# Softmax's second half moved, x loaded as f32 and cast on VectorE, and output groups alternating with the next tile's second router half

### What does this kernel compute?

```python
x = x + attn(layernorm(x))     # qkv of rms-normed x; q, k normed over tokens; 8 heads of 16x16 softmax
x = x + ffn(layernorm(x))

def ffn(x):
    Q, K = x @ W_Q.T, x @ W_K.T
    fwd = branch(Q, K, V_fwd, W_fwd, U_fwd)
    inv = branch(Q @ W_inv.T, K @ W_inv.T, W_inv_exp, V_inv, U_inv)
    return (fwd + alpha * inv) @ W_O.T

def branch(Q, K, V, W, U):     # 8 experts of rank 64
    prod = (Q @ V) * cumsum(K @ W, axis=tokens)
    h = gelu(Q @ router_w1.T + b1)
    weights = softmax(h @ router_w2.T + b2 + expert_bias)
    return ((prod * weights) @ U + weights @ b) / arange(1, T + 1)
```

### Which lines change?

The softmax's second half moves from the third chunk of the running sums to the sixth (not in the last tile), and the transposes of its result from the seventh to the eighth. The spread weights of tile s-1 come before the projections of tile s+1 and end one chunk earlier. Each output group of tile s-1 now stands before one router group of the second branch. x of the first stage is loaded as f32 by SyncE's queue, into three buffers that lie over later weights; VectorE casts it to bf16 and ScalarE squares the f32. The weights U and WOT come in four pieces each, one after each landed tile of x, and WQ is asked for earlier.

```diff
@@ -95,15 +95,19 @@
     return ap_[:, c * w:(c + 1) * w]
 
 
+
+SPREAD_AT = [(0,), (1, 2), (3,), (4,), (5,), (6,), (7,), ()]
+
+
 def _vorder():
 
     order = []
     for s in range(NT):
         for k in range(NCH):
+            if s >= 1:
+                order += [(s - 1, "wr", w) for w in SPREAD_AT[k]]
             if s + 1 < NT:
                 order.append((s + 1, "proj", k))
-            if s >= 1:
-                order.append((s - 1, "wr", k))
         if s >= 1:
             order += [(s - 1, "out", k) for k in range(NCH)]
         for k in range(NCH):
@@ -146,8 +150,8 @@
 
     AhF = sb("AhF", [128, NCH * D], BF16)
     AhI = sb("AhI", [128, NCH * D], BF16)
-    AvF = sb("AvF", [128, NCH * KR], BF16)
-    AvI = sb("AvI", [128, NCH * KR], BF16)
+    AvFI = sb("AvFI", [128, 2 * NCH * KR], BF16)
+    AvF, AvI = AvFI[:, 0:NCH * KR], AvFI[:, NCH * KR:2 * NCH * KR]
     R1Tb = nc.alloc_sbuf_tensor("R1Tb", [128, NCH * D], BF16)
     Bfi = R1Tb.ap()
     R1Tb = R1Tb.ap()
@@ -218,14 +222,15 @@
     Mb = at("Mb", [128, NCH * D], BF16, 48 * KB)
     Cb = at("Cb", [128, NCH * KR], BF16, 48 * KB)
 
-    x16 = [at(f"x16_{i}", [128, NCH * TILE], BF16, (48 + 8 * i) * KB) for i in range(4)]
-    xsq = at("xsq", [128, NCH * TILE], BF16, 80 * KB)
-    wqc = at("wqc", [128, NCH * 384], BF16, 88 * KB)
-    wqf = at("wqf", [128, NCH * 384], F32, 36 * KB)
-    qk = [at(f"qk{i}", [128, 2 * TILE], BF16, (32 + 2 * i) * KB) for i in range(2)]
-    trs = [at(f"trs{i}", [128, 1024], BF16, (36 + 2 * i) * KB) for i in range(2)]
-    nsqj = at("nsqj", [128, TILE], BF16, 40 * KB)
-    ssb = [ssb0, at("ssb1", [128, TILE], F32, 42 * KB)]
+    xf = [AhF.bitcast(F32), AhI.bitcast(F32), AvFI.bitcast(F32)]
+    x16 = [at(f"x16_{i}", [128, NCH * TILE], BF16, (48 + 8 * i) * KB) for i in range(3)]
+    xsq = at("xsq", [128, NCH * TILE], BF16, 72 * KB)
+    wqf = at("wqf", [128, NCH * 384], F32, 32 * KB)
+    wqc = at("wqc", [128, NCH * 384], BF16, 80 * KB)
+    qk = [at(f"qk{i}", [128, 2 * TILE], BF16, (86 + 2 * i) * KB) for i in range(2)]
+    trs = [at(f"trs{i}", [128, 1024], BF16, (90 + 2 * i) * KB) for i in range(2)]
+    nsqj = at("nsqj", [128, TILE], BF16, 94 * KB)
+    ssb = [ssb0, at("ssb1", [128, TILE], F32, 95 * KB)]
     woutb = at("woutb", [128, D], BF16, 48 * KB)
     maskS = at("maskS", [128, 128], F32, 50 * KB)
     simsb = at("simsb", [128, 128], F32, 51 * KB)
...
@@ -274,10 +279,10 @@
 
         def a_stats(t):
             b0 = 2 * (t % 2)
-            e.wait_ge(S[f"x_in{t % 4}"], 16 * (t // 4 + 1))
+            e.wait_ge(S["a_cast"], t + 1)
             if t >= 2:
                 e.wait_ge(S["a_var"], t - 1)
-            column_sums(b0, negid, x16[t % 4], S["a_negm"])
+            column_sums(b0, negid, x16[t % 3], S["a_negm"])
             e.wait_ge(S["a_sq"], t + 1)
             column_sums(b0 + 1, invd, xsq, S["a_msq"])
 
@@ -288,7 +293,7 @@
                     e.wait_ge(S["a_ev"], g - 1)
                 for c in range(NCH):
                     i = e.matmul(bank[4 + g % 2], wqc[:, c * 384 + oc * 128:c * 384 + (oc + 1) * 128],
-                                 rch(x16[t % 4], c), start=(c == 0), stop=(c == NCH - 1))
+                                 rch(x16[t % 3], c), start=(c == 0), stop=(c == NCH - 1))
                 i.then_inc(S["a_qkv"], 1)
 
         def a_transpose(t):
...
@@ -497,16 +502,16 @@
                 h_group(s, 0, jc)
                 if jc == 4:
                     logits(s, 0)
-                if more:
-                    proj(s + 1, jc)
                 if s >= 1:
                     if jc == 0:
                         e.wait_ge(S["wfm"], s)
-                    spread(s - 1, jc)
-            if s >= 1:
-                for dc in range(NCH):
-                    out_group(s - 1, dc)
+                    for k in SPREAD_AT[jc]:
+                        spread(s - 1, k)
+                if more:
+                    proj(s + 1, jc)
             for jc in range(NCH):
+                if s >= 1:
+                    out_group(s - 1, jc)
                 h_group(s, 1, jc)
                 if jc == 0:
                     logits(s, 1)
@@ -521,7 +526,7 @@
                 branch_mm(s, "xv", kc)
                 if kc == 1:
                     logits_by_token(s)
-                if kc == (3 if last else 6):
+                if kc == (3 if last else 7):
                     weights_by_expert(s)
                 if last and kc >= 4:
                     if kc == 4:
@@ -536,6 +541,14 @@
                          (epsA, EPS_LN * EPS_RMS), (epsB, EPS_LN), (wfm, 0.0), (bO, 0.0)):
             i = e.memset(ap_, val)
         i.then_inc(S["consts"], 1)
+
+        def a_cast(t):
+            e.wait_ge(S[f"x_in{t % 3}"], 16 * (t // 3 + 1))
+            if t >= 3:
+                e.wait_ge(S["a_qkv"], 3 * (t - 2))
+            e.tensor_copy(x16[t % 3], xf[t % 3]).then_inc(S["a_cast"], 1)
+
+        a_cast(0)
         e.wait_ge(S["ld_wqkv"], 16)
         e.wait_ge(S["ld_gamma"], 16)
         for c in range(NCH):
@@ -571,8 +584,11 @@
                 e.wait_ge(S["a_gram"], t - 1)
             e.tensor_copy(trs[t % 2], bank16[6]).then_inc(S["a_trs"], 1)
 
+        a_cast(1)
         a_var(0)
         for t in range(NT):
+            if t + 2 < NT:
+                a_cast(t + 2)
             if t + 1 < NT:
                 a_var(t + 1)
             a_qkv(t)
@@ -740,10 +756,11 @@
             if more:
                 e.wait_ge(S[f"y_in{(s + 1) % 3}"], 16 * ((s + 1) // 3 + 1))
             for k in range(NCH):
+                if s >= 1:
+                    for w in SPREAD_AT[k]:
+                        weighted(s - 1, w)
                 if more:
                     residual(s + 1, k)
-                if s >= 1:
-                    weighted(s - 1, k)
                 if more and k >= 3:
                     add_square(s + 1, k - 2)
             if more and s == 0:
@@ -767,7 +784,7 @@
                 product(s, kc)
                 if kc == 1:
                     softmax_front(s)
-                if kc == 2:
+                if kc == (2 if last else 5):
                     softmax_back(s)
                 if last and kc >= 4:
                     weighted(s, 2 * (kc - 4))
@@ -784,10 +801,10 @@
 
     def scalar_program(e):
         def a_sq(t):
-            e.wait_ge(S[f"x_in{t % 4}"], 16 * (t // 4 + 1))
+            e.wait_ge(S[f"x_in{t % 3}"], 16 * (t // 3 + 1))
             if t >= 1:
                 e.wait_ge(S["a_msq"], t)
-            e.activation(xsq, x16[t % 4], AF.Square).then_inc(S["a_sq"], 1)
+            e.activation(xsq, xf[t % 3], AF.Square).then_inc(S["a_sq"], 1)
 
         def a_scale(t):
             e.wait_ge(S["a_negm"], t + 1)
@@ -911,17 +928,30 @@
             e.copy(wfm[0:16, :], bank16[2][0:16, 0:TILE]).then_inc(S["wfm"], 1)
 
     def sync_program(e):
-        for dst, name in ((wqf, "wqkvT"), (gammaS, "gamma"), (tempS, "temp"), (identf, "ident"),
-                          (alphaS, "alpha"), (alpha16, "alpha16"), (r1bS, "r1b"),
+        def x_load(t):
+            if t >= 3:
+                e.wait_ge(S["a_cast"], t - 2)
+                e.wait_ge(S["a_sq"], t - 2)
+            e.dma_start(out=xf[t % 3], in_=dx[t * 128:(t + 1) * 128, :]).then_inc(S[f"x_in{t % 3}"], 16)
+
+        e.dma_start(out=gammaS, in_=dw["gamma"]).then_inc(S["ld_gamma"], 16)
+        e.dma_start(out=tempS, in_=dw["temp"]).then_inc(S["ld_temp"], 16)
+        x_load(0)
+        e.dma_start(out=wqf, in_=dw["wqkvT"]).then_inc(S["ld_wqkv"], 16)
+        x_load(1)
+        x_load(2)
+        for dst, name in ((identf, "ident"), (alphaS, "alpha"), (alpha16, "alpha16"), (r1bS, "r1b"),
                           (r2bS, "r2b"), (ebS, "eb"), (nvinvS, "nvinv"), (selS, "sel")):
-            key = {"wqkvT": "ld_wqkv", "ident": "ld_identf"}.get(name, "ld_" + name)
+            key = {"ident": "ld_identf"}.get(name, "ld_" + name)
             e.dma_start(out=dst, in_=dw[name]).then_inc(S[key], 16)
+        for t in range(3, NT):
+            x_load(t)
 
         def load(s):
             e.dma_start(out=ybuf[s % 3], in_=dx[s * 128:(s + 1) * 128, :]).then_inc(S[f"y_in{s % 3}"], 16)
 
         e.wait_ge(S["a_qkv"], 3 * NT)
-        e.wait_ge(S["a_sq"], NT)
+        e.wait_ge(S["a_msq"], NT)
         e.dma_start(out=maskS, in_=dw["mask"]).then_inc(S["ld_mask"], 16)
         load(0)
         e.wait_ge(S["fold_mm"], FOLD["BF"])
@@ -942,28 +972,18 @@
         def load(dst, name, key):
             e.dma_start(out=dst, in_=dw[name]).then_inc(S[key], 16)
 
-        def x_load(t):
-            if t >= 4:
-                e.wait_ge(S["a_qkv"], 3 * (t - 3))
-                e.wait_ge(S["a_sq"], t - 3)
-            e.dma_start(out=x16[t % 4], in_=dx[t * 128:(t + 1) * 128, :]).then_inc(S[f"x_in{t % 4}"], 16)
-
-        for t in range(4):
-            x_load(t)
-            if t == 0:
-                load(identb, "ident", "ld_identb")
-        for t in range(4, NT):
-            x_load(t)
-        load(Ub, "U", "ld_U")
```

(13 more changed lines are left out.)

### What did one profiled run look like?

One profiled execution on the slowest core, in us unless ns is written; L12 is line 12 of the kernel. 1 busy time (PEld: TensorE's weight loads), 2 busy tenths in 40 slices (PEclk: granted clock), 3 DMA queues, 4 the chain that ended last, 5 costly groups with the idle time before them and its releaser, 6 DMA issues.

```text
span 954.8 us, 12470 instructions; the slowest of 8 cores (943.9 to 954.8 us)
## 1 busy us (share of the span) xinstructions
PE 899.9 (94%) x4297; PEld 402.8 (42%) x4297; DVE 452.0 (47%) x656; ACT 262.0 (27%) x389; POOL 224.8 (24%) x203
## 2 busy tenths in 40 slices
PE   2699999999999999999999999999999999989998
PEld 0244444444444444444444444444444444434443
DVE  1333323223322466726817745682783666363173
ACT  2467321431112513131330412223041231311200
POOL 1001000000000471242416317133440722520000
PEclk9799999999999999999999999999999999999999
DMA  9468999117242000120030030013004002001102
GB/s 171 76 116 139 175 214 155 35 39 121 57 132 89 1 1 1 76 102 1 34 144 0 2 143 34 1 51 126 1 1 177 1 1 89 1 1 45 45 1 88
DMA packets 10892, 64.08 MB, mean 67 GB/s; under 512 B 2512, under 2 KB 2896, under 8 KB 7248
## 3 DMA queue, kind: packets, MB, share of 16 engines
q0 software_dynamic: 3456, 27.99, 17.4%
q1 hardware_dynamic: 7376, 35.31, 9.8%
HBM read 74.50 MB, written 16.78 MB: 96 GB/s over the span
## 4 chain that ended last, share of the span: by engine, by line
PE 85%; DVE 5%; DMA 5%; issue 3%; ACT 1%; DVEq 0%; ACTq 0%; POOLq 0%
PE pb L422 22%; PE pb L456 21%; PE pb L336 16%; PE pb L470 11%; PE pb L290 4%; DMA WQb<-WQ 3%; PE pb L272 3%; DVE smxQ L703 2%; DMA x<-xT 2%; PE pb L466 1%; PE pb L462 1%; PE pb L438 1%; PE pb L432 1%; DVE P L686 1%; ACT xsq L790 1%
## 5 line engine op out<-in xcount | busy, mean ns | idle before, releaser
L885 ACT ACTIVATE hsb<-pb,r1bS 128x512 bf16<-128x512 f32 x128 | 87.7, 687 | 228.3 <-PE pb L422 227.8
L470 PE MATMUL pb<-P,UO 128*128 128x512 bf16 x512 | 121.9, 379 | 4.4 <-DVE P L686 4.4
L456 PE MATMUL pb<-yn,R1Tb 128*128 128x512 bf16 x512 | 122.2, 382 | 1.7 <-DVE cumS L680 1.7
L422 PE MATMUL pb<-yn,AhF 128*128 128x512 bf16 x512 | 121.0, 379 | 1.5 <-DVE R1Tb L587 1.0
L422 PE MATMUL pb<-yn,AhI 128*128 128x512 bf16 x512 | 114.5, 380 | 0.0
L669 DVE TENSOR_TENSOR_SCAN cumS<-onesCol,carry,pb 128x512 f32<-128x512 f32 x56 | 71.6, 1279 | 74.3 <-PE pb L456 74.3
L999 POOL TENSOR_TENSOR yn<-ybuf,accM 128x512 bf16<-128x512 f32 x56 | 68.9, 1268 | 156.8 <-ACT accM L905 156.8
L470 PEld LDWEIGHTS pb<-P,UO 128*128 128x128 bf16 x512 | 49.9, 97 | 65.1 <-issue 7.2
L422 PEld LDWEIGHTS pb<-yn,AhF 128*128 128x128 bf16 x512 | 49.7, 98 | 62.7 <-issue 3.3
L456 PEld LDWEIGHTS pb<-yn,R1Tb 128*128 128x128 bf16 x512 | 49.6, 100 | 61.2 <-issue 5.0
L422 PEld LDWEIGHTS pb<-yn,AhI 128*128 128x128 bf16 x512 | 49.3, 98 | 60.4 <-issue 2.0
(11 more groups left out here) (178 smaller groups left out, 987.8 us busy)
## 6 DMA issues: line engine op xcount, KB each, us to landing
ybuf<-xT SPq DMA_DIRECT2D x8, 2048.0 KB, 8.0
outT<-ybuf SPq DMA_DIRECT2D x32, 512.0 KB, 2.7
x<-xT POOLq DMA_DIRECT2D x8, 1024.0 KB, 12.7
Ub<-U POOLq DMA_DIRECT2D x1, 2048.0 KB, 23.3
WOTb<-WOT POOLq DMA_DIRECT2D x1, 2048.0 KB, 35.3
R1Tb<-R1T POOLq DMA_DIRECT2D x1, 2048.0 KB, 47.5
WQb<-WQ POOLq DMA_DIRECT2D x1, 2048.0 KB, 32.9
WINTb<-WINT POOLq DMA_DIRECT2D x1, 2048.0 KB, 23.1
```

The source lines that it names most:

```text
L422: i = e.matmul(bank[n % 2], w[:, c * D + jc * 128:c * D + (jc + 1) * 128], rch(yn[s % 2], c), start=(c == 0), stop=(c == NCH - 1))
L456: i = e.matmul(bank[k], w[:, c * KR + (kc % 4) * 128:c * KR + (kc % 4 + 1) * 128], rch(yn[s % 2], c), start=(c == 0), stop=(c == NCH - 1))
L470: i = e.matmul(bank[k], UO[:, kc * D + dc * 128:kc * D + (dc + 1) * 128], rch(P2, kc), start=False, stop=(kc == NCH - 1))
L885: e.activation(hsb[n % 6], bank[n % 2], AF.Gelu, bias=r1bS[:, k % 8:k % 8 + 1]).then_inc(S["gelu"], 1)
```

### How fast was the old version?

| | |
|---|---|
| time, median of 3 runs (lowest to highest) | 959.0 us (957.88 to 1032.66) |
| profiled execution, its own time | 956.46 us |
| its span, slowest core (all cores) | 954.8 us (943.9 to 954.8) |
| TensorE busy | 899.9 us (94%) |
| VectorE busy | 452.0 us (47%) |
| ScalarE busy | 262.0 us (27%) |
| GpSimd busy | 224.8 us (24%) |
| first stage, to the folds | 0 to 110.4 us |
| folds | 110.4 to 303.66 us |
| tile loop | 303.66 to 954.8 us |
| chain that ended last: TensorE, VectorE, DMA | 85%, 5%, 5% |

### What was predicted before the run?

TensorE, busy in 94% of the span, was taken to bound the kernel, so only its waits could be won. 959.0 - 15.8 - 1.9 - 1.0 + 11.5 = 951.8, say 951 us, range 940 to 962.

### Did it help?

Change in run time: -1.7%.

The kernel took 941.75 us, median of 4 runs (941.62 to 941.98), against 958.44 us for the kernel before (median of 4, 956.99 to 1032.66). The ratio is 0.9831, 95% interval 0.9812 to 0.9850: 16.2 us faster, where 8 were forecast.

The account below looks back on a forecast made before the run.

Parts of the forecast that it names:

- 11.4 + 4.4 = 15.8 us: Tile loop: TensorE's waits for the scan, 11.4 us, and for the weighted products, 4.4 us, both go, together about 15.8 us.
- 11.5 for the cast: First stage: VectorE's cast of x delays five tiles by 2.3 us each, 11.5 us in all.
- 1.0 for an earlier start: First stage: the first tile of x lands earlier, but is then cast with the qkv weights behind it; 1 us saved.
- 1.9 for the weights: Weights loaded in pieces save TensorE's waits for WOT and WQ, 1.2 + 0.7 = 1.9 us.
- The stall: Softmax's second half: a 128x8 VectorE multiply takes 4.39 us, ending only with GpSimd's normalisation; late scans cost TensorE 11.4 us.
- The wait for the weighted products: Tile loop: TensorE waits 4.4 us in all for the weighted products; this wait should go too.
- the spreads ending one chunk earlier: Tile loop: spreads drawn one chunk forward should remove the wait for the weighted products, 4.4 us.
- the 2.3: First stage: delay per tile from casting x ahead of the square, 2.8 - 0.5 = 2.3 us, paid by five tiles.
- The slack ahead of the column sums: First stage: the square ends at 56.68, the second column sums start at 57.16, so only 0.48 us is slack.
- The 2.8: First stage: estimated time in us of VectorE's cast of 4096 columns, below the 4.2 us bound for its fixed part.
- the bound from this row: First stage: from 521 ns for a 128x512 cast, 4096 columns cost at most 4.2 us.
- The waits for x that the prediction feared: Slower case, first stage: x lands late, some 6 us of waits, with a 4.2 us cast; about 965 us.

### Why was the prediction half right?

It forecast 8 us, and 16.2 came. The mechanisms that it named are those that the runs show. The step that failed is the size of two terms, both off to the same side. It took the wait rows of TensorE in the tile loop, 11.4 + 4.4 = 15.8 us, as all that the loop could gain: the loop gained 21.1. And it put the first stage and the loads at 8.6 us (11.5 for the cast, less 1.0 for an earlier start and 1.9 for the weights): they cost 4.9. Its terms add up to 7.2 us (951.8 was rounded down to 951); the 5.3 and the 3.7 us by which the two were off make up the rest.

**What made the kernel faster is the loop, 21.1 us.** With the old first stage and the new loop the kernel took 0.9780 of the time before, about 936.9 us. The larger part is one small VectorE instruction that waited for GpSimd: with the softmax's second half moved behind GpSimd's run and nothing else, the kernel took 0.9847, 14.7 us less. The rest came with the new order of the spreads: with both the kernel took 0.9778, some 6.6 us less again. The intervals of these two ratios meet, but the traces have the second step in each tile, 79.25 against 78.09 us.

**The stall: mechanism right, size short.** The prediction held that a 128x8 multiply took 4.39 us because it could only end with GpSimd's normalisation, and that the scans behind it made TensorE wait 11.4 us. That was so. The timeline before has it:

```profile
591.89 0.69 DVE L680 TENSOR_TENSOR cumS<-cumS,pb 128x512 f32<-128x512 f32 x1 [0.19 <-PE pb L456]
...
597.79 1.28 DVE L669 TENSOR_TENSOR_SCAN cumS<-onesCol,carry,pb 128x512 f32<-128x512 f32 x1
...
599.22 1.89 PE L456 MATMUL pb<-yn,AvI 128*128 128x512 bf16 x8 [2.32 <-DVE cumS L669]
```

GpSimd's normalisation ran from 588.49 for 9.00 us, to 597.49. The product at 591.89, with an operand in PSUM, took its usual 0.69 us meanwhile. The multiply, of two SBUF operands, began at 593.12 and ended after 4.39 us at 597.51; only then came the scan at 597.79 for which TensorE waited. Bringing GpSimd forward instead, by alternating the output groups, cleared the same stall with the softmax left in place, in all tiles but the first (0.49 us instead of 4.39). The Trainium skill, "SBUF — State Buffer", section "SBUF: two separate sides", says that a VectorE instruction with two SBUF inputs and a GpSimd instruction that reads SBUF need the same port pair, which whoever starts first holds for its whole instruction. The trace agrees in that the multiply waited, but shows more: GpSimd's eight instructions run 9.00 us together, and the multiply waited here through all that were left, not through one.

The five waits came to 11.4 us in the rows, but from the second branch group of the first tile to that of the last the move alone saved 13.9 (565.3 to 551.4). In the first tile 1.6 us (83.30 against 81.71) was clock: behind the wait of 2.21 us the granted clock was 0.72 over 6 us, a stretch partly at the lower of the two levels, 1.2 GHz, and eight matmuls took 2.50 and 3.01 us there instead of 1.89. The other 0.9 is that a wait row shows each loss some 0.16 us too short (below).

**The wait for the weighted products: gone as forecast, and worth more than its row.** The prediction counted 4.4 us, 0.73 in each of six tiles. The order of the spreads took 1.16 us from each tile (79.25 to 78.09), 7.3 us over the same stretch. Before, in one tile:

```profile
547.15 0.68 DVE L686 TENSOR_TENSOR P<-cumS,pb 128x512 bf16<-128x512 f32 x1
...
547.43 1.27 POOL L990 TENSOR_TENSOR accM<-accM,ybuf 128x512 f32<-128x512 f32 x1 [1.35 <-DVE ybuf L661]
...
547.49 0.38 PE L462 MATMUL pb<-wfm,Eselb 128*128 128x512 bf16 x1
...
547.75 1.50 DVE L715 TENSOR_TENSOR varb<-varb,yn 128x512 f32<-128x512 f32 x1
...
547.97 0.38 PE L466 MATMUL pb<-wfm,bO 128*128 128x512 bf16 x1
...
548.19 1.67 PE L470 MATMUL pb<-P,UO 128*128 128x512 bf16 x7
...
549.17 0.67 DVE L661 TENSOR_TENSOR ybuf<-ybuf,pb 128x512 f32<-128x512 f32 x1
...
549.77 0.68 DVE L686 TENSOR_TENSOR P<-cumS,pb 128x512 bf16<-128x512 f32 x1
...
550.59 0.38 PE L470 MATMUL pb<-P,UO 128*128 128x512 bf16 x1 [0.73 <-DVE P L686]
```

and after:

```profile
542.34 0.68 DVE L731 TENSOR_TENSOR varb<-varb,yn 128x512 f32<-128x512 f32 x1
...
542.62 1.53 POOL L1010 TENSOR_TENSOR accM<-accM,ybuf 128x512 f32<-128x512 f32 x1 [0.63 <-DVE ybuf L677]
```

The two engines met here as well. Before, the weighted product stood between the residual and the sum of squares, so GpSimd's sum, which the residual releases, started first, the sum of squares took 1.50 us, and the next residual and product came behind it. After, the sum of squares follows the residual at once, starts first and takes 0.68 us; GpSimd pays, with 1.53 us instead of 1.27, and no wait row of TensorE comes from it. Over the kernel the mean of the 42 sums of squares fell from 1222 to 739 ns, while that of GpSimd's sums rose from 1297 to 1474 (groups by form, before and after):

```profile
L715 DVE TENSOR_TENSOR varb<-varb,yn 128x512 f32<-128x512 f32 x42 | 51.3, 1222 | 0.2
```

```profile
L731 DVE TENSOR_TENSOR varb<-varb,yn 128x512 f32<-128x512 f32 x42 | 31.0, 739 | 0.2
```

That freed 20 us of VectorE just ahead of the output groups, and the prediction had not seen it. It had counted on the spreads ending one chunk earlier. No run has one without the other, so which of them took the wait away, or whether either would have done, stays open.

**A wait row is a lower bound.** Matmuls of a row stand 0.216 us apart while each lasts 0.38, so a row that counts from the end of the record before misses 0.16 us. In the rows above the seventh matmul begins at about 549.49 (548.19 + 6 x 0.216), the eighth at 550.59: 1.10 us instead of 0.22, a loss of 0.88, where the row says 0.73. And a short wait has no row at all: the first matmul of the output group, L466, begins 0.48 us after the one before it instead of 0.22, because by the ring of three banks it needs the one that the weighted product of 547.15 empties. That product ended at 547.83, and 0.14 us lie between it and the matmul, as between the product of 549.77 and the last matmul. That is 0.26 us more, in each of the six tiles with the wait. The 0.88 and the 0.26 are 1.14 of the 1.16 us per tile. So 15.8 us of wait rows stood for 21.2, of which 1.6 were clock.

**The first stage: direction right, cost too high.** The prediction had the cast delay the square of x, and with it the second column sums, by 2.3 us in each of five tiles, 11.5 in all. That chain is the one that runs after:

```profile
70.71 3.62 PE L295 MATMUL pb<-x,wqc 128*128 128x512 bf16 x16
...
71.04 0.69 DVE L585 COPY trs<-pb 128x1024 bf16<-128x1024 bf16 x1 [4.32 <-PE pb L306]
...
71.65 2.28 DVE L549 CAST x<-AvFI 128x4096 bf16<-128x4096 f32 x1
...
73.85 0.68 DVE L568 TENSOR_TENSOR varb<-pb,m2b 128x512 f32<-128x512 f32 x1
...
75.28 1.89 PE L295 MATMUL pb<-x,wqc 128*128 128x512 bf16 x8 [0.96 <-DVE qk L579]
...
76.03 3.60 ACT L807 ACTIVATE xsq<-AvFI 128x4096 bf16<-128x4096 f32 x1
...
79.78 1.89 PE L277 MATMUL pb<-xsq,invd 128*128 128x512 bf16 x8 [0.66 <-ACT xsq L807]
...
81.95 2.32 PE L295 MATMUL pb<-x,wqc 128*128 128x512 bf16 x10
```

TensorE now waits twice per tile (0.96 and 0.66 us in the rows, and 0.16 more each, as above), and a tile takes 11.24 us (70.71 to 81.95) instead of 9.31 (50.02 to 59.33 before): 1.9 us in each of five tiles, 9.7 in all. Both parts of the 2.3 were off. The cast took 2.28 us, not 2.8. The slack ahead of the column sums was not 0.48 us but 0.33, since they start 0.15 us behind the square even when they wait for it (79.78 against 76.03 + 3.60). 2.28 - 0.33 = 1.95.

The 2.8 was scaled from a mean of seven casts of 512 columns, 521 ns. The mean hides one long cast (least, median and longest, before):

```profile
L720 DVE CAST hiS<-varb x7: 419/421/1125, 324.6 to 798.4; 128x512 bf16<-128x512 f32 x7
```

Eight times the usual 0.42 us is 3.4, so the bound from this row was 3.4 us and not 4.2. The Trainium skill, "VectorE: DVE Perf Modes", section "The perf-mode tier table (the rule you actually need)", gives 1227 ns for a copy of 2048 f32 columns in SBUF, from which 2.45 us would be an estimate for 4096. The trace agrees to 7%: 2.28 us for the cast to bf16.

The other terms are read from the TensorE rows of all eight cores, since a single pair of cores misleads (means; in brackets the first and the last core):

| us | before | after |
|---|---|---|
| first q, k, v matmul | 38.5 (37.3 to 40.0) | 37.3 (35.9 to 39.2) |
| from there to the first fold | 70.3 | 79.9 |
| first fold to the loop | 193.3 | 191.9 |
| loop begins | 302.2 (299.7 to 304.8) | 309.1 (308.1 to 309.9) |

The start gained 1.2 us, much as the 1.0 counted; between the two slowest cores alone it would seem to be 4.1 (35.88 against 39.95). Of the weights' waits, the one for WQ lies behind the first fold, a stretch that lost 1.4 us; the one for WOT lies ahead of it, inside the second line of the table. After, no core has either of them.

So the loop begins 6.9 us later on the mean core, but the kernel lost 4.9, to some 3 us either way (0.9831 against 0.9780 with the old first stage and the new loop). The metric is the slowest core, and the old first stage let the cores drift apart: with it and the new loop they began the loop between 300.8 and 306.3 us, 303.7 on the mean, while now all of them begin it within 1.9 us. The mean moved by 5.4 us against that kernel, the last core by 3.6; the 4.9 lies between. The prediction had no term for this, and why the cores now keep together is not shown; the cast, the loads and the pieces of the weights were not run one by one.

The waits for x that the prediction feared came once on the slowest core: the fourth tile landed 30.8 us after it was asked for (chain after), and TensorE waited 3.4 us. On six of the eight cores no wait of that kind was longer than 1.0 us.

```profile
17.38 30.83 DMA AhF<-xT
52.01 2.58 PE pb L295 x8
```

When it was asked for, the second and third tile were still on their way (they landed at 26.0 and 32.9 us); what held it up is not shown.

**What did nothing.** The alternation of output groups with router groups, which gives the change a third of its name, adds nothing once the softmax is moved: 936.7 us without it, 936.9 with it, and 78.09 us per tile in both.

### What carries over to other kernels?

When a tiny VectorE instruction lasts microseconds, look at what GpSimd runs at that time, and compare the ends; then move either of the two: moving the multiply cured every tile here, moving GpSimd's run all but the first. Where VectorE and GpSimd are released by the same event and both work in SBUF, put the one on which the path hangs first; here that took its mean from 1222 to 739 ns. On several cores, count such a stall on each core: it came one to five times, and the slowest core set the time. Compare stages over all cores too: two slowest cores differ in more than the change. Take a wait row of TensorE as a lower bound, and compare stretches between equal marks. Before scaling a mean, read the least, the median and the longest behind it.

### What was not expected of the hardware?

Whether the multiply waits for one of GpSimd's instructions or for all that are left does not follow from when it starts. On core 0 of the kernel before it started 4.63 to 4.66 us into GpSimd's run in six tiles. In five of them it took 4.38 or 4.39 us, to GpSimd's end. In the sixth it took 1.03 us and ended 5.67 us into the run, about where the fifth of eight equal parts of 8.99 us ends (5.62):

```profile
752.03 8.99 POOL L1003 TENSOR_TENSOR yn<-yn,ssb 128x512 bf16<-128x512 bf16 x8
...
756.67 1.03 DVE L703 TENSOR_TENSOR smxQ<-nvinvS,sumM 128x8 f32<-128x8 f32 x1
```

On core 6, 4.63 us into one such run (583.09 to 592.10), it came in after 1.03 us, and the next instruction after 1.08. What decides between the two is not shown.

A wait of TensorE of only 2.2 us could be followed by some microseconds at the lower clock, and need not be. With the new order of spreads and output groups and the softmax left in place, the slowest core's stall in the first tile ended so (stretches: width, PE busy, ..., granted clock third from the end):

```profile
354.00:358.00 4.00, 1.79 (x7) 0.54 (x6) 3.69 (x6) 0.00 (x0) 1.20 (x2) 0.87 0.00 0
358.00:362.00 4.00, 3.95 (x14) 1.61 (x14) 1.71 (x3) 0.00 (x0) 0.00 (x0) 0.71 0.00 2
```

Core 0 of the kernel before shows the same behind its first stall (0.72), but 1.00 in the whole tile with its second.
